# Four low-rank merges as one 128-row product each, with the outer factor's remainder moved between partitions

## Chip, cores, metric

The kernel runs on one core of one Trainium2 chip. The metric is the device time in microseconds of one execution, taken as the median of the runs shown. Everything is float32 at the interface; products on TensorE use operands split into a rounded part ("hi", type fp32r) and a remainder ("lo", the value less its hi), so that a product of two split operands takes three passes: hi times hi, lo times hi, hi times lo.

## What is computed

The input `x` has 8 batches of 128 tokens of 128 features. Two layers follow each other, each added to its input.

The first layer is a mixture of four experts and a shared one, each a 128 to 512 to 128 network with a tanh-gelu, with expert weights per batch from a small gate. The second is a low-rank adaptation per batch:

```python
c = layernorm(ada_emb) * ln_gamma + ln_beta
w = gelu(c @ W1 + bias1) @ W2 + bias2
a1, b1, a2, b2 = [t.reshape(B, D, R) for t in jnp.split(w, 4, axis=-1)]   # R = 8
u = jnp.einsum('btd,bdr->btr', x, a2)
mid = gelu(x @ base_down + jnp.einsum('btr,blr->btl', u, b2))
v = jnp.einsum('blr,btl->btr', b1, mid)
out = jnp.einsum('btl,kl->btk', mid, base_up) + jnp.einsum('bkr,btr->btk', a1, v)
return x + out
```

The kernel doesn't apply the rank-8 factors to the tokens. It makes one full 128x128 matrix per batch, WM = base_down + a2 b2^T and WO = base_up^T + b1 a1^T, and multiplies the tokens with these. Building WM and WO from the factors is what is called a merge here.

## The kernel before

**Units of work.** The batches are in two halves of four. A half has five experts, an expert four chunks of 128 hidden columns, so there are 40 chunks, numbered 0 to 39. For a chunk TensorE makes three products into a bank Z (`z_first`, `z_last`, L495, L498, L505), ScalarE applies the gelu (L434) and writes the hi part of the result (L444), VectorE writes the remainder `h_lo` (L830), and TensorE makes three products into a bank Y (`y_product`, L522, L525, L527). Z has four banks: `z_first(i)` waits for the `h_lo` of chunk i-4. The y products run three chunks behind the z products.

**Order by hand.** Each engine has its own written order. TensorE's loop makes z(i), then the side jobs of step i, then y(i-3). The four merges are side jobs of steps 34, 35, 37 and 38. VectorE's loop makes `h_lo` of chunk i, then the side jobs of step i: `adaptive_sum` at 27, `adaptive_split` at 28, `adaptive_left` at 29, and the four `merge_out` at 33, 34, 36 and 37. Between them stand the expert accumulations (L854).

**The factors.** `adaptive` makes all four factors of all batches as one bank S[0], called `lr`: 128 rows, 4x128 columns (a1, b1, a2, b2). A half hf has the rows 64hf to 64hf+63. Its first 32 rows (8 ranks of 4 batches) come from the hi part of the hidden vector and its next 32 from the lo part; four transfers between partitions (L317, `other`) bring each group to the other, and `adaptive_sum` (L886) adds them, so that afterwards both groups of 32 rows hold the full values.

**A merge before.** For half hf, `left` has two planes of 128 rows, zero outside the half. In plane 0 the first 32 rows hold the hi part of the inner factor (brought by a transfer from `lr_hi`, L322) and the next 32 its remainder (L902, `adaptive_left`). Plane 1 has the hi part in the first 32 rows alone, from the same transfer. GpSimd multiplies the outer factor, spread over the four batches, with a mask of the rows that belong to a batch (L402): once with the hi part and once with the remainder, for each of WM and WO. A merge is then two products of 512 columns (L573, L574): plane 0 times the spread hi part, plane 1 times the spread remainder. `merge_out` (L910) adds the fixed matrix. SyncE issues the transfers in the order L317 (four), L322 (two), then the output.

The first merge waits for `left_ok`, `left_in` and two spreads; the second also for bank S[0]. GpSimd, after its four spreads, adds a bias to the first half of `acc` (L360), which the first product with WM (L587) waits for, as it waits for all four `merge_out`.

Of the kernel before, what the change touches and what calls it, by code (L numbers as in the profile page):

```python
# [27 lines left out]
ALU = mybir.AluOpType  # L28
ACT = mybir.ActivationFunctionType
AX = mybir.AxisListType  # L30
F32 = mybir.dt.float32
F32R = mybir.dt.float32r
# [11 lines left out]
def moe_lowrank_kernel(nc, xT_d, w_d, cols_d, rows_d, base_d, W2_d, b2_d, out_d):  # L44
    D, B, T = xT_d.shape
# [6 lines left out]
    Q = QD // D  # L52
# [3 lines left out]
    HALVES = 2  # L56
    HB = B // HALVES
# [4 lines left out]
    HALF_ROWS = HB * R  # L62
# [7 lines left out]
    with ExitStack() as ctx:  # L70
        def sb(name, shape, dt=F32):
            return ctx.enter_context(nc.sbuf_tensor(name, shape, dt))

        def pb(name):
            return ctx.enter_context(nc.psum_tensor(name, [128, 512], F32))

        def sem(name):
            return ctx.enter_context(nc.semaphore(name))
# [64 lines left out]

        summand = sb("summand", [128, QD])
        other = sb("other", [128, QD])
        lr_hi = sb("lr_hi", [128, Q, D], F32R)
        lr_lo = sb("lr_lo", [128, 2, D])
        left = sb("left", [128, HALVES, 2, 2, D], F32R)

        spread = sb("spread", [128, 2, 2, HB, D], F32R)  # L150
        WM = sb("WM", [128, B, 128])
        WO = sb("WO", [128, B, 128])

# [4 lines left out]
        S = [pb(f"S{i}") for i in range(2)]  # L158

        SMALL = S[1]  # L160
        lr = S[0][:].rearrange("p (q d) -> p q d", q=Q)
# [41 lines left out]
        spread_ok = sem("spread_ok")  # L203
# [6 lines left out]
        merge_ok = sem("merge_ok")  # L210
# [37 lines left out]
        lr_hi_ok = sem("lr_hi_ok")  # L248
        lr_lo_ok = sem("lr_lo_ok")
        left_zero = sem("left_zero")  # L250
        left_ok = sem("left_ok")
        left_in = sem("left_in")
        merged = sem("merged")
        lo_ok = sem("lo_ok")
        acc_ok = sem("acc_ok")
# [25 lines left out]

        def half(hf):
            return slice(hf * HB, (hf + 1) * HB)


        PIECES = ((0, HB), (HB, HB + HB // 2), (HB + HB // 2, B))
# [5 lines left out]
        @block.sync  # L292
        def _(sp):
            def load_w(k):
                e, f = ORDER[k // 2], k % 2
                sp.dma_start(w[:, e, f, :], w_d[e, :, f * H:(f + 1) * H]).then_inc(w_in[k], 16)

            sp.dma_start(rows[:], rows_d).then_inc(rows_in, 16)
            sp.dma_start(xT[:, half(0), :], xT_d[:, half(0), :]).then_inc(x_in[0], 16)
            load_w(0)  # L300
            load_w(1)
            sp.dma_start(xT[:, half(1), :], xT_d[:, half(1), :]).then_inc(x_in[1], 16)
            for k in range(2, 2 * NE):
                load_w(k)
            for c in range(2):
                rs = slice(c * R // 2, (c + 1) * R // 2)
                sp.dma_start(W2[:, rs, :], W2_d[:, rs, :]).then_inc(W2_in[c], 16)
            sp.dma_start(base[:], base_d).then_inc(base_in, 16)
            sp.wait_ge(b2_zero, 1)
            for hf in range(HALVES):  # L310
                sp.dma_start(b2[hf * 64:hf * 64 + HALF_ROWS, :],
                             b2_d.unsqueeze(1).broadcast_to([R, HB, QD])).then_inc(b2_in, 16)

            sp.wait_ge(summand_ok, 1)
            for p0 in range(0, 128, 32):
                p1 = p0 + 32 if p0 % 64 == 0 else p0 - 32
                sp.dma_start(other[p0:p0 + 32, :], summand[p1:p1 + 32, :]).then_inc(other_in, 16)  # L317
            sp.wait_ge(left_zero, 1)
            sp.wait_ge(lr_hi_ok, 1)
            for hf in range(HALVES):  # L320
                r0 = slice(hf * 64, hf * 64 + HALF_ROWS)
                sp.dma_start(left[r0, hf].bitcast(F32),  # L322
                             lr_hi[r0, 1:3, :].bitcast(F32).unsqueeze(1).broadcast_to([HALF_ROWS, 2, 2, D])).then_inc(left_in, 16)
            for n, (b0, b1) in enumerate(PIECES):
                sp.wait_ge(o_copied, n + 1)
                sp.dma_start(out_d[:, b0:b1, :], oT[:, b0:b1, :]).then_inc(out_done, 16)
            sp.wait_ge(out_done, 16 * len(PIECES))

        @block.gpsimd
        def _(pool):  # L330
# [25 lines left out]
            def add_bias(hf, src):  # L356

                xs = half(hf)
                for g, (_, p0, n) in enumerate(REGIONS):
                    pool.tensor_tensor(acc[:, xs, p0:p0 + n], src[:, xs, p0:p0 + n],  # L360
                                       br[:, g, xs].unsqueeze(2).broadcast_to([128, HB, n]),
                                       ALU.add).then_inc(xb_ok, 1)
# [17 lines left out]
            for r in range(R):  # L380
                if r == R // 2:
# [6 lines left out]
                pool.tensor_tensor(W2_lo[:, r, :], W2[:, r, :], W2_hi[:, r, :].bitcast(F32),  # L388
                                   ALU.subtract).then_inc(W2_lo_ok, 1)

            pool.memset(left[:].bitcast(F32), 0.0).then_inc(left_zero, 1)
            pool.wait_ge(br_step, 5)
            add_bias(1, xT)

            pool.wait_ge(lr_hi_ok, 1)
            for kind, q in ((0, 3), (1, 0)):
                for part in range(2):
                    src = lr_hi[:, q, :].bitcast(F32)
                    if part == 1:
                        pool.wait_ge(lr_lo_ok, 1)  # L400
                        src = lr_lo[:, q // 3, :]
                    pool.tensor_tensor(spread[:, kind, part], src.unsqueeze(1).broadcast_to([128, HB, D]),  # L402
                                       own.unsqueeze(2).broadcast_to([128, HB, D]),
                                       ALU.mult).then_inc(spread_ok, 1)

# [4 lines left out]
        def _(act):  # L410
# [17 lines left out]
            def gelu(i):  # L428
                _, e, c, _ = unit(i)
                lo, hi = SPAN[e]  # L430
                n = HB * (hi - lo)
                act.wait_ge(z_ok, i + 1)
                b = EB1 + e * NC + c
                nc.scalar.activation(Z[i % NZ][:, 0:n], Z[i % NZ][:, 0:n], ACT.Gelu_apprx_tanh,  # L434
                                     bias=cols[:, b:b + 1]).then_inc(h_ok, 1)

            def hidden_hi(i):
                _, e, _, _ = unit(i)
                lo, hi = SPAN[e]
                n = HB * (hi - lo)  # L440
                act.wait_ge(h_ok, i + 1)
                if i >= NH:
                    act.wait_ge(y_ok, i - NH + 1)
                nc.scalar.activation(h_hi[:, i % NH, 0:n], Z[i % NZ][:, 0:n], ACT.Copy).then_inc(hi_ok, 1)  # L444
# [15 lines left out]
        def _(pe):  # L460
# [39 lines left out]
            def z_last(i):  # L500
                _, e, c, _ = unit(i)
                o, (e, f, ws), (xs, ts) = z_tiles(i)
                if c == 0:
                    wait_split(pe, 2 * ORDER.index(e))
                pe.matmul(o, w_lo[:, e, f, ws], x_hi[:, xs, ts], start=False, stop=True).then_inc(z_ok, 1)  # L505
# [52 lines left out]
            def merge(m):  # L558

                hf, kind = m % 2, m // 2  # L560
                if m == 0:
                    pe.wait_ge(left_ok, HALVES)
                    pe.wait_ge(left_in, 16 * HALVES)
                pe.wait_ge(spread_ok, 2 * (kind + 1))
                if m == 0:
                    pe.wait_ge(wbc_copied, 1)
                elif m == 1:
                    pe.wait_ge(summand_ok, 1)
                else:
                    pe.wait_ge(merged, m - 1)  # L570
                hi, lo = (spread[:, kind, part].rearrange("p b n -> p (b n)") for part in range(2))

                pe.matmul(S[1 - m % 2][:], left[:, hf, 0, 1 - kind, :], hi, start=True, stop=False)  # L573
                pe.matmul(S[1 - m % 2][:], left[:, hf, 1, 1 - kind, :], lo, start=False, stop=True).then_inc(merge_ok, 1)  # L574

            def mid_product(n):
                b0, b1 = PIECES[n]
# [52 lines left out]
        def _(dve):  # L630
# [257 lines left out]

            def adaptive_split():
                dve.wait_ge(lr_ok, 1)  # L890
                nc.vector.tensor_copy(lr_hi[:], lr).then_inc(lr_hi_ok, 1)  # L891
                dve.wait_ge(lr_hi_ok, 1)
                nc.vector.tensor_tensor(lr_lo[:], lr[:, 0:4:3, :], lr_hi[:, 0:4:3, :].bitcast(F32),
                                        ALU.subtract).then_inc(lr_lo_ok, 1)

            def adaptive_left():

                dve.wait_ge(lr_hi_ok, 1)
                dve.wait_ge(left_zero, 1)
                for hf in range(HALVES):  # L900
                    r1 = slice(hf * 64 + HALF_ROWS, hf * 64 + 2 * HALF_ROWS)
                    nc.vector.tensor_tensor(left[r1, hf, 0], lr[r1, 1:3, :], lr_hi[r1, 1:3, :].bitcast(F32),  # L902
                                            ALU.subtract).then_inc(left_ok, 1)

            def merge_out(m):
                hf, kind = m % 2, m // 2
# [41 lines left out]
            for u in range(1, HALVES * NE - 1):  # L948
                i = NC * (u + 1) - 1 + LAG + (u == 1)
# [77 lines left out]
```

## Time and profile before

| | us |
|---|---|
| median of 3 runs | 70.52 |
| lowest, highest | 70.34, 71.82 |
| profiled execution | 70.61 |
| its span, first to last instruction | 68.8 |
| outside the span | 1.81 |
| TensorE busy | 64.5 (94% of the span) |
| VectorE busy | 52.3 (76%) |
| ScalarE busy | 51.3 (75%) |
| GpSimd busy | 38.2 (56%) |

The profile is of one execution. Matmuls overlap: the time that one takes on TensorE is the distance from its start to the next one's, not its duration. DMA-issuing instructions of SyncE are shown as SPq.

### The profile page before, as it was taken

Reading aid. Unit: us, or ns where it says so; the run is one execution under the profiler, and the core shown is the slowest. Engines: PE = TensorE matmul, PEld = TensorE weight load, DVE = VectorE, ACT = ScalarE, POOL = GpSimd, SP = SyncE. Lnnn points to the kernel's source line nnn. Section 1 sums busy time; section 2 is a strip of 40 time slices with the busy share of each in tenths; the row PEclk is TensorE's granted clock in tenths of the full one; section 3 lists DMA queues with packets and bytes.
Section 4 is the critical chain, followed back from the end, with each engine's and each line's share of the span. In section 5 each row is a group of like instructions: output and inputs, shape, how many; then the busy total and the mean of one; then the engine's idle time right before and its main releaser. Section 6 shows DMA issues by size and latency. Waiting matters only on the chain.

```text
span 68.8 us, 1128 instructions
## 1 busy us (share of the span) xinstructions
PE 64.5 (94%) x318; PEld 53.4 (78%) x318; DVE 52.3 (76%) x143; ACT 51.3 (75%) x90; POOL 38.2 (56%) x48
## 2 busy tenths in 40 slices
PE   3998998999999999999999999999999999999940
PEld 3736845687888989999788887878888899999830
DVE  0359799886999997835589885599999869878640
ACT  0836899999999888777667769899998669685400
POOL 6790778999669939999999700000799300000000
PEclk9999999999999999999999999999999999999999
DMA  0988899999999993000000001310030000000034
GB/s 1 257 292 250 299 379 419 445 424 412 387 358 371 414 414 124 10 5 5 0 0 0 0 0 26 89 46 0 0 76 0 0 0 0 0 5 0 0 157 148
DMA packets 3926, 10.00 MB, mean 145 GB/s; under 512 B 520, under 2 KB 1168, under 8 KB 3408
## 3 DMA queue, kind: packets, MB, share of 16 engines
q1 hardware_dynamic: 3040, 6.43, 26.7%
q0 software_dynamic: 720, 3.41, 14.4%
q10 hardware_dynamic: 160, 0.10, 0.5%
q8 instruction: 2, 0.03, 0.2%
q14 instruction: 4, 0.03, 0.1%
HBM read 9.02 MB, written 0.52 MB: 139 GB/s over the span
## 4 chain that ended last, share of the span: by engine, by line
PE 79%; DMA 8%; DVE 5%; SPq 3%; issue 1%
PE Y L527 12%; PE Y L522 11%; PE Y L525 11%; PE Z L498 10%; PE Z L505 10%; PE Z L495 10%; DMA w<-in_w 8%; PE S L553 3%; PE S L554 3%; DVE w_hi L633 2%; DVE h_lo L830 2%; PE Z L596 2%; PE S L574 1%; PE S L573 1%; PE S L596 1%; PE Z L587 1%
## 5 line engine op out<-in xcount | busy, mean ns | idle before, releaser
L434 ACT ACTIVATE Z<-Z,cols 128x512 f32<-128x512 f32 (+1 forms) x40 | 24.2, 605 | 7.5 <-PE Z L505 6.6
L830 DVE TENSOR_TENSOR h_lo<-Z,h_hi 128x512 fp32r<-128x512 f32 (+1 forms) x40 | 24.6, 615 | 6.7 <-ACT h_hi L444 6.1
L444 ACT ACTIVATE h_hi<-Z 128x512 fp32r<-128x512 f32 (+1 forms) x39 | 21.2, 544 | 1.2
L527 PE MATMUL Y<-h_lo,w_hi 128*128 128x512 f32 (+1 forms) x40 | 14.8, 369 | 0.2 <-DVE h_lo L830 0.2
L522 PE MATMUL Y<-h_hi,w_hi 128*128 128x512 f32 (+1 forms) x40 | 14.9, 372 | 0.0
L495 PE MATMUL Z<-x_hi,w_hi 128*128 128x512 f32 (+1 forms) x40 | 14.6, 366 | 0.2 <-DVE w_hi L633 0.2
L498 PE MATMUL Z<-x_lo,w_hi 128*128 128x512 f32 (+1 forms) x40 | 14.6, 366 | 0.0
L525 PE MATMUL Y<-h_hi,w_lo 128*128 128x512 f32 (+1 forms) x40 | 14.5, 364 | 0.0
L505 PE MATMUL Z<-x_hi,w_lo 128*128 128x512 f32 (+1 forms) x40 | 14.5, 367 | 0.0
L353 POOL TENSOR_TENSOR w_lo<-w,w_hi 128x512 fp32r<-128x512 f32 x9 | 11.5, 1290 | 4.2 <-DVE w_hi L633 2.9
L388 POOL TENSOR_TENSOR W_lo<-W,W_hi 128x512 fp32r<-128x512 f32 x8 | 10.1, 1295 | 1.1 <-DMA W_hi<-in_W 1.1
L854 DVE SCALAR_TENSOR_TENSOR acc<-Y,wbc,acc 128x128 f32<-128x128 f32 (+1 forms) x32 | 8.8, 320 | 0.4 <-PE Y L527 0.3
L527 PEld LDWEIGHTS Y<-h_lo,w_hi 128*128 128x128 f32 x40 | 7.5, 188 | 2.0 <-DVE h_lo L830 1.0
L495 PEld LDWEIGHTS Z<-x_hi,w_hi 128*128 128x128 f32 x40 | 7.5, 188 | 1.6 <-issue 0.5
L522 PEld LDWEIGHTS Y<-h_hi,w_hi 128*128 128x128 f32 x40 | 7.5, 188 | 1.5 <-DVE w_hi L633 0.3
L525 PEld LDWEIGHTS Y<-h_hi,w_lo 128*128 128x128 f32 x40 | 7.5, 188 | 1.2
L505 PEld LDWEIGHTS Z<-x_hi,w_lo 128*128 128x128 f32 x40 | 7.5, 188 | 1.2 <-POOL w_lo L353 0.2
L498 PEld LDWEIGHTS Z<-x_lo,w_hi 128*128 128x128 f32 x40 | 7.5, 188 | 1.2
L402 POOL TENSOR_TENSOR spread<-lr_hi,cols 128x512 fp32r<-128x512 f32 x2 | 2.1, 1040 | 9.5 <-DVE lr_hi L891 9.5
L466 PE MATMUL Y<-warm 128*128 128x512 f32 x9 | 4.3, 619 | 1.1 <-DVE warm L922 1.1
L466 PEld LDWEIGHTS Y<-warm 128*128 128x128 f32 x9 | 2.6, 297 | 1.5 <-DVE warm L922 1.1
L553 PE MATMUL S<-W_hi,wide 128*128 128x512 f32 x8 | 3.2, 403 | 0.0
(118 smaller groups left out, 69.4 us busy)
## 6 DMA issues: line engine op xcount, KB each, us to landing
w<-in_w SPq DMA_DIRECT2D x10, 256.0 KB, 5.9
W<-in_W SPq DMA_DIRECT2D x2, 1024.0 KB, 9.6
W_hi<-in_W POOLq DMA_DIRECT2D x2, 1024.0 KB, 9.7
w_hi<-in_w POOLq DMA_DIRECT2D x2, 512.0 KB, 8.4
xT<-in_xT SPq DMA_DIRECT2D x2, 256.0 KB, 3.7
x_hi<-in_xT POOLq DMA_DIRECT2D x1, 256.0 KB, 5.6
other<-summand SPq DMA_DIRECT2D x4, 64.0 KB, 2.0
out<-oT SPq DMA_DIRECT2D x1, 256.0 KB, 2.0
```

Source lines behind the costliest of these rows:

```text
L353: pool.tensor_tensor(w_part(w_lo, k), w_part(w, k), w_part(w_hi, k).bitcast(F32), ALU.subtract).then_inc(w_lo_pool, 1)
L388: pool.tensor_tensor(W2_lo[:, r, :], W2[:, r, :], W2_hi[:, r, :].bitcast(F32), ALU.subtract).then_inc(W2_lo_ok, 1)
L434: nc.scalar.activation(Z[i % NZ][:, 0:n], Z[i % NZ][:, 0:n], ACT.Gelu_apprx_tanh, bias=cols[:, b:b + 1]).then_inc(h_ok, 1)
L444: nc.scalar.activation(h_hi[:, i % NH, 0:n], Z[i % NZ][:, 0:n], ACT.Copy).then_inc(hi_ok, 1)
L495: pe.matmul(o, w_hi[:, e, f, ws], x_hi[:, xs, ts], start=True, stop=False)
L498: pe.matmul(o, w_hi[:, e, f, ws], x_lo[:, xs, ts], start=False, stop=False)
L505: pe.matmul(o, w_lo[:, e, f, ws], x_hi[:, xs, ts], start=False, stop=True).then_inc(z_ok, 1)
L522: pe.matmul(o, w_hi[:, e, 1, ws], h_hi[:, s, 0:n], start=(c == 0), stop=False)
L525: pe.matmul(o, w_lo[:, e, 1, ws], h_hi[:, s, 0:n], start=False, stop=False)
L527: pe.matmul(o, w_hi[:, e, 1, ws], h_lo[:, s, 0:n], start=False, stop=(c == NC - 1)).then_inc(y_ok, 1)
L830: nc.vector.tensor_tensor(h_lo[:, s, 0:n], Z[i % NZ][:, 0:n], h_hi[:, s, 0:n].bitcast(F32), ALU.subtract).then_inc(lo_ok, 1)
L854: ins = nc.vector.scalar_tensor_tensor(out=acc[:, b, lo:hi], in0=y[:, j * n:(j + 1) * n], scalar=wbc[:, b, e:e + 1], in1=acc[:, b, lo:hi], ...
```

## The change

A merge becomes one product over all 128 rows. The hi part of the inner factor is put in three groups of rows instead of two planes: the half's first 32 rows, and also the first 32 rows of the other half. The new tile `factor` holds the outer factor: its hi part in the half's own 64 rows, and its remainder in the other half's first 32 rows, where a transfer from `lr_lo` brings it. So the one product sums hi times hi, lo times hi and hi times lo.

On VectorE `adaptive_split` becomes five instructions (hi part of the inner factors, two hi parts of the outer factors of 64 rows each, two remainders of 64 rows each) in place of two. On SyncE there are two transfers to `factor` and, behind them, four to `left`, 32 rows of 1 KB each, in place of two to `left`. GpSimd still makes four spreads, each now for one half and one kind, from `factor`, and each waits for the transfer of its half. The first merge waits for all four transfers to `left` and for the first spread.

```diff
-        left = sb("left", [128, HALVES, 2, 2, D], F32R)
+        left = sb("left", [128, HALVES, 2, D], F32R)
+        factor = sb("factor", [128, HALVES, 2, D], F32R)
...
+            sp.wait_ge(factor_zero, 1)
+            sp.wait_ge(lr_lo_ok, HALVES)
+            for hf in range(HALVES):
+                sp.dma_start(factor[upper(1 - hf), hf].bitcast(F32), lr_lo[upper(hf)]).then_inc(factor_in[hf], 16)
             sp.wait_ge(left_zero, 1)
             sp.wait_ge(lr_hi_ok, 1)
             for hf in range(HALVES):
-                r0 = slice(hf * 64, hf * 64 + HALF_ROWS)
-                sp.dma_start(left[r0, hf].bitcast(F32),
-                             lr_hi[r0, 1:3, :].bitcast(F32).unsqueeze(1).broadcast_to([HALF_ROWS, 2, 2, D])).then_inc(left_in, 16)
+                for rows_to in (upper(hf), upper(1 - hf)):
+                    sp.dma_start(left[rows_to, hf].bitcast(F32), lr_hi[upper(hf)].bitcast(F32)).then_inc(left_in, 16)
...
+            pool.memset(factor[:].bitcast(F32), 0.0).then_inc(factor_zero, 1)
             pool.memset(left[:].bitcast(F32), 0.0).then_inc(left_zero, 1)
...
-            pool.wait_ge(lr_hi_ok, 1)
-            for kind, q in ((0, 3), (1, 0)):
-                for part in range(2):
-                    src = lr_hi[:, q, :].bitcast(F32)
-                    if part == 1:
-                        pool.wait_ge(lr_lo_ok, 1)
-                        src = lr_lo[:, q // 3, :]
-                    pool.tensor_tensor(spread[:, kind, part], src.unsqueeze(1).broadcast_to([128, HB, D]),
+            pool.wait_ge(factor_ok, HALVES)
+            for kind in range(2):
+                for hf in range(HALVES):
+                    pool.wait_ge(factor_in[hf], 16)
+                    pool.tensor_tensor(spread[:, kind, hf],
+                                       factor[:, hf, 1 - kind, :].bitcast(F32).unsqueeze(1).broadcast_to([128, HB, D]),
...
                 if m == 0:
                     pe.wait_ge(left_ok, HALVES)
-                    pe.wait_ge(left_in, 16 * HALVES)
-                pe.wait_ge(spread_ok, 2 * (kind + 1))
+                    pe.wait_ge(left_in, 32 * HALVES)
+                pe.wait_ge(spread_ok, m + 1)
...
-                pe.matmul(S[1 - m % 2][:], left[:, hf, 0, 1 - kind, :], hi, start=True, stop=False)
-                pe.matmul(S[1 - m % 2][:], left[:, hf, 1, 1 - kind, :], lo, start=False, stop=True).then_inc(merge_ok, 1)
+                pe.matmul(S[1 - m % 2][:], left[:, hf, 1 - kind, :], spread[:, kind, hf].rearrange("p b n -> p (b n)"),
+                          start=True, stop=True).then_inc(merge_ok, 1)
...
             def adaptive_split():
                 dve.wait_ge(lr_ok, 1)
-                nc.vector.tensor_copy(lr_hi[:], lr).then_inc(lr_hi_ok, 1)
-                dve.wait_ge(lr_hi_ok, 1)
-                nc.vector.tensor_tensor(lr_lo[:], lr[:, 0:4:3, :], lr_hi[:, 0:4:3, :].bitcast(F32),
-                                        ALU.subtract).then_inc(lr_lo_ok, 1)
+                nc.vector.tensor_copy(lr_hi[:], lr[:, 1:3, :]).then_inc(lr_hi_ok, 1)
+                dve.wait_ge(factor_zero, 1)
+                for hf in range(HALVES):
+                    h = slice(hf * 64, hf * 64 + 2 * HALF_ROWS)
+                    nc.vector.tensor_copy(factor[h, hf], lr[h, 0:4:3, :]).then_inc(factor_ok, 1)
+                for hf in range(HALVES):
+                    h = slice(hf * 64, hf * 64 + 2 * HALF_ROWS)
+                    dve.wait_ge(factor_ok, hf + 1)
+                    nc.vector.tensor_tensor(lr_lo[h], lr[h, 0:4:3, :], factor[h, hf].bitcast(F32),
+                                            ALU.subtract).then_inc(lr_lo_ok, 1)
```

`upper(hf)` is the first 32 rows of half hf, `lower(hf)` the next 32.

## Rows read from the trace of the kernel before

**Rows 1.** The page: busy time of each engine, and granted clock by slices.

```profile
PE 64.5 (94%) x318; PEld 53.4 (78%) x318; DVE 52.3 (76%) x143; ACT 51.3 (75%) x90; POOL 38.2 (56%) x48
...
PEclk9999999999999999999999999999999999999999
```

**Rows 2.** Waits of TensorE over the whole span: us in total, times, longest us.

```profile
PE Y L466 <- DVE warm L922: 1.1, 1, 1.1
PE Z L495 <- DVE w_hi L633: 0.2, 1, 0.2
PE Y L527 <- DVE h_lo L830: 0.2, 1, 0.2
```

**Rows 3.** Timeline of TensorE, 51 to 60 us: start us, us, instruction.

```profile
51.54 0.39 PE L527 MATMUL Y<-h_lo,w_hi 128*128 128x512 f32 x1
...
52.71 0.40 PE L527 MATMUL Y<-h_lo,w_hi 128*128 128x512 f32 x1
...
53.43 0.39 PE L573 MATMUL S<-spread,left 128*128 128x512 f32 x1
53.66 0.39 PE L574 MATMUL S<-spread,left 128*128 128x512 f32 x1
53.89 0.39 PE L522 MATMUL Y<-h_hi,w_hi 128*128 128x512 f32 x1
...
58.84 0.39 PE L573 MATMUL S<-spread,left 128*128 128x512 f32 x1
59.07 0.40 PE L574 MATMUL S<-spread,left 128*128 128x512 f32 x1
59.30 0.32 PE L522 MATMUL Y<-h_hi,w_hi 128*128 128x344 f32 x1
```

**Rows 4.** Timeline of VectorE, 47 to 51 us: also idle time before and its releaser.

```profile
47.86 0.68 DVE L891 CAST lr_hi<-S 128x512 fp32r<-128x512 f32 x1
48.58 0.43 DVE L893 TENSOR_TENSOR lr_lo<-S,lr_hi 128x256 f32<-128x256 f32 x1
48.92 0.68 DVE L830 TENSOR_TENSOR h_lo<-Z,h_hi 128x512 fp32r<-128x512 f32 x1
49.63 0.88 DVE L902 TENSOR_TENSOR left<-S,lr_hi 32x256 fp32r<-32x256 f32 x2
50.54 0.69 DVE L830 TENSOR_TENSOR h_lo<-Z,h_hi 128x512 fp32r<-128x512 f32 x1
```

**Rows 5.** Timeline of SyncE's queue, whole span, in part.

```profile
41.58 2.49 SPq L317 DMA_DIRECT2D other<-summand  x4
48.64 1.31 SPq L322 DMA_DIRECT2D left<-lr_hi  x2
```

**Rows 6.** Issues by line: ns min/median/max, first and last start us.

```profile
L317 SPq DMA_DIRECT2D other<-summand x4: 588/590/591, 41.6 to 43.5; - x4
L322 SPq DMA_DIRECT2D left<-lr_hi x2: 598/634/669, 48.6 to 49.4; - x2
L311 SPq DMA_DIRECT2D b<-in_b x2: 677/760/842, 9.1 to 10.0; - x2
L326 SPq DMA_DIRECT2D out<-oT x3: 344/369/373, 64.9 to 66.7; - x3
```

**Rows 7.** Tile `left`: from a transfer's issue to its landing.

```profile
DMA to landing us min/median/max: 2.0/2.0/2.1
```

**Rows 8.** Timeline of GpSimd, 48 to 54 us.

```profile
48.62 1.04 POOL L402 TENSOR_TENSOR spread<-lr_hi,cols 128x512 fp32r<-128x512 f32 x1 [9.50 <-DVE lr_hi L891]
...
51.62 1.04 POOL L402 TENSOR_TENSOR spread<-lr_lo,cols 128x512 fp32r<-128x512 f32 x1
52.62 1.33 POOL L360 TENSOR_TENSOR acc<-acc,br 128x168 f32<-128x168 f32 x3
```

**Rows 9.** Timeline of TensorE from its first product on, and the first product with WM.

```profile
1.06 3.36 PE L466 MATMUL Y<-warm 128*128 128x512 f32 x7 [1.06 <-DVE warm L922]
...
6.39 0.39 PE L498 MATMUL Z<-x_lo,w_hi 128*128 128x512 f32 x1
6.62 0.40 PE L495 MATMUL Z<-x_hi,w_hi 128*128 128x512 f32 x1
...
61.21 1.05 PE L587 MATMUL S<-acc,WM 128*128 128x128 f32 x8
```

More of the change, by code:

```diff
@@ L145, in moe_lowrank_kernel @@
         other = sb("other", [128, QD])
-        lr_hi = sb("lr_hi", [128, Q, D], F32R)
+        lr_hi = sb("lr_hi", [128, 2, D], F32R)
         lr_lo = sb("lr_lo", [128, 2, D])
-        left = sb("left", [128, HALVES, 2, 2, D], F32R)
-        spread = sb("spread", [128, 2, 2, HB, D], F32R)
+        left = sb("left", [128, HALVES, 2, D], F32R)
+        factor = sb("factor", [128, HALVES, 2, D], F32R)
+        spread = sb("spread", [128, 2, HALVES, HB, D], F32R)
         WM = sb("WM", [128, B, 128])
@@ L252, in moe_lowrank_kernel @@
         left_in = sem("left_in")
+        factor_zero = sem("factor_zero")
+        factor_ok = sem("factor_ok")
+        factor_in = [sem(f"factor_in{i}") for i in range(HALVES)]
         merged = sem("merged")
@@ L283, in half, with upper, lower @@
             return slice(hf * HB, (hf + 1) * HB)
+        def upper(hf):
+            return slice(hf * 64, hf * 64 + HALF_ROWS)
+        def lower(hf):
+            return slice(hf * 64 + HALF_ROWS, hf * 64 + 2 * HALF_ROWS)
         PIECES = ((0, HB), (HB, HB + HB // 2), (HB + HB // 2, B))
@@ L570, in merge @@
                     pe.wait_ge(merged, m - 1)
-                hi, lo = (spread[:, kind, part].rearrange("p b n -> p (b n)") for part in range(2))
-                pe.matmul(S[1 - m % 2][:], left[:, hf, 0, 1 - kind, :], hi, start=True, stop=False)
-                pe.matmul(S[1 - m % 2][:], left[:, hf, 1, 1 - kind, :], lo, start=False, stop=True).then_inc(merge_ok, 1)
+                pe.matmul(S[1 - m % 2][:], left[:, hf, 1 - kind, :], spread[:, kind, hf].rearrange("p b n -> p (b n)"),
+                          start=True, stop=True).then_inc(merge_ok, 1)
             def mid_product(n):
@@ L900, in adaptive_left @@
                 for hf in range(HALVES):
-                    r1 = slice(hf * 64 + HALF_ROWS, hf * 64 + 2 * HALF_ROWS)
-                    nc.vector.tensor_tensor(left[r1, hf, 0], lr[r1, 1:3, :], lr_hi[r1, 1:3, :].bitcast(F32),
-                                            ALU.subtract).then_inc(left_ok, 1)
+                    nc.vector.tensor_tensor(left[lower(hf), hf], lr[lower(hf), 1:3, :],
+                                            lr_hi[lower(hf)].bitcast(F32), ALU.subtract).then_inc(left_ok, 1)
             def merge_out(m):
```

## Prediction

> **What bounds the kernel now.** I read the busy times first: TensorE is busy 64.5 us of a span of 68.8, no other engine over 52.3 [rows 1]. Then TensorE's waits: after the wait at its very start only two are listed, of 0.2 us each, and none is at a merge [rows 2]. So around the merges a product taken off TensorE is time taken off the span, and a wait put in front of TensorE is time added to it. Last I read the timelines of the four other queues that feed a merge, for when each operand is ready and when TensorE comes to it. That second number is the measure of everything below: the first merge starts at 53.43 us [rows 3].
>
> How much room do the operands have today? SyncE issues the two transfers to `left` from 48.64 us on, in 1.31 us altogether; the second begins at about 48.64 + 1.31 - 0.6 = 49.3 and lands 2.0 us later, at 51.4 [rows 5 to 7]. The first two of the four spreads on GpSimd, one microsecond apart from 48.62 on, are done at about 50.7 [rows 8]. Both are 2 us or more ahead of 53.43, which is why no wait shows. The change makes this path longer.
>
> **What it removes on TensorE.** Each merge is two products, whose starts lie 0.23 us apart (53.43, 53.66, 53.89; the last merge 58.84, 59.07, 59.30) [rows 3]. One of two goes, in four merges: 4 x 0.23 = 0.92 us, all of it on the bounding engine, so -0.92.
>
> **What it puts on VectorE.** The step begins at 47.86 [rows 4]. The hi part of the inner factors is now a cast of 128x256 in place of 128x512. The 128x256 instruction before (the remainder, L893) lasts 0.43 us, and the next one starts 0.34 after it [rows 4]. Behind it come two casts of 64x256 and two subtractions of 64x256. No instruction of 64 rows stands in these rows; the nearest are the two of 32 rows (L902), which together take 0.88 us, with the next at 50.54: 0.45 each, start to start, so they don't overlap the next as L893 does [rows 4]. I take the price of the 32-row ones for each change of start row and the 0.34 where the start row stays: the first cast begins at 47.86 + 0.34 = 48.20, then 48.66, 49.12, 49.58, and the second subtraction ends at 50.01. With 0.34 throughout it would end at 47.86 + 4 x 0.34 + 0.43 = 49.65. This end is when SyncE may go on. Before, SyncE started 0.10 us after the cast of `lr_hi` ended (48.54 to 48.64) [rows 4, 5]; so the first new issue is at 50.11 (49.75 at the low end).
>
> The Trainium skill has a rule for this (VectorE: DVE Perf Modes, section on two Vector instructions with no wait between them): an instruction whose input or output starts in another group of 32 partitions than the last one's begins only when all earlier ones are finished. It counts here for 64-row instructions, which no row shows: by it the last subtraction ends at 50.01, if it didn't hold for them at 49.65, which is 0.36 us less in the sum.
>
> What waits behind it on VectorE: `h_lo` of chunk 29 moves from 48.92 to 50.04, by 1.1 us, and that of chunk 30 from 50.54 to about 51.7. TensorE reads them at 51.54 and 52.71; they end, moved, at about 50.7 and 52.35 [rows 3, 4]. So 0.9 and 0.35 us of cover are left and I cost it at nothing. If that cover were gone, the delay would stand in front of the first merge, which waits longer anyway (next part), and would be swallowed there.
>
> **What it puts on SyncE.** Six transfers in place of two, and the four that the first merge waits for are the last four of them. An issue costs 0.59 us for a 32-row transfer between partitions (four to `other`; start to start (2.49 - 0.59) / 3 = 0.63), 0.60 and 0.67 for the two to `left` [rows 5, 6]. The lowest bound is 0.37 for the output transfers, with 0.05 between them 0.42; the highest 0.76 for the two of bias rows, 0.80 start to start [rows 6]. I take 0.64, since the four to `other` are 32 rows from partitions to partitions, as the new ones are. The sixth issue starts at 50.11 + 5 x 0.64 = 53.31 and lands 2.0 us later [rows 7], at 55.3. Half the bytes should not help: the four to `other` and the two to `left` have the same 64 KB, and the output ones with 256 and 128 KB cost less to issue than either [rows 6]. TensorE comes to the merge at 53.43 and waits 55.3 - 53.43 = 1.9 us. The bounds: 49.75 + 5 x 0.42 + 2.0 = 53.85, a wait of 0.4; and 50.11 + 5 x 0.80 + 2.1 = 56.2, a wait of 2.8.
>
> **What it does on GpSimd.** One more clearing, but of halved `left`: the same bytes in 37 to 38 us, ten microseconds before use. The spreads start when the first transfer to `factor` has landed, 50.11 + 2.0 = 52.1, and the first is done at 53.15, the fourth at 56.2 [rows 7, 8]. The first merge needs only the first spread, so it is earlier than the last transfer to `left`; the second needs that of 54.2, and comes after the first. The bias addition of 1.33 us ends at about 57.5, and TensorE needs it at 61.21 [rows 8, 9]. Nothing.
>
> **What is late next.** While TensorE waits at the first merge, ScalarE and VectorE finish what they have: VectorE's `merge_out` of this merge stands behind `h_lo` of chunk 33 and holds back that of chunk 34, exactly as far behind the merge as today. Later merges have no new late operand. Nothing gives the wait back, as TensorE has no other wait to the end of the y products [rows 2].
>
> **Sum.** -0.92 + 1.9 = +1.0 us. The profiled execution of 70.61 becomes 71.6; the median lies 0.09 below it, so 71.5.
>
> **Rivals.** *Cheap issues, not slower.* If the issues of these small transfers follow one another as the output's do (0.42 us), the sixth lands at 50.11 + 2.1 + 2.0 = 54.2, the wait is 0.8, and the sum -0.1; with the low end of VectorE too, the wait is 0.4 and the sum -0.5: 70.0 to 70.4. It decides when the sixth landing is before 53.43 + 0.92 = 54.35, that is for an issue distance under 0.45 us. For it speaks only that these issues are of fewer bytes; against it the four to `other` at 0.63. *The transfers are hidden altogether.* Then it is -0.92: 69.6. That would want all landings by 53.43, an issue distance of 0.26, less than any row. The Trainium skill (DMA: Bandwidth & Descriptors, section on issuing engines not being separate queues) calls the time to initiate a DMA on the sequencer usually small relative to the DMA itself. By this, with issues at no cost, it would be this rival; the trace doesn't agree, as an issue is 0.59 of 2.0 us. *Dear issues.* At 0.80 apart the wait is 2.8 and the sum +1.9: 72.4. *The clock falls in the wait.* The granted clock is at its 2.4 GHz level in all slices [rows 1], and nothing in the middle of this kernel shows a pause of 1.9 us. But the first seven products, after 1.06 us of idleness, take 3.36 us, 0.48 each against 0.23 later [rows 9], as at 1.2 GHz, though the page's slices show the full level there too [rows 1]. If the products after the wait did so for as long as at the start (1.06 to 6.39, 5.3 us), half of it is lost: +2.6, at 74.1.
>
> **How the numbers follow.** Forecast with a wait of 1.2 to 2.5 us: 0.71. Cheap issues 0.14, hidden 0.03, dear issues 0.08, clock 0.04. The range of 8 in 10: it leaves out hidden and the lower part of the cheap case below, the clock and the extreme of the dear case above: 70.4 to 72.4. Two per cent of the median, about what a measurement of this kernel can tell from no change, is 1.4 us: faster needs below 69.1, which no case reaches by its centre (0.01). Slower needs over 71.9, a wait over 2.3 us or an issue distance over about 0.73: the clock, the dear case and the upper part of the forecast, 0.20. The rest, 0.79, is within.
>
> **What would show it.** TensorE's waits should list one of about 1.9 us in front of the merge, released by a transfer to `left`; its start should lie at about 55.3, that of the next product 0.23 later. SyncE should show six issues from 50.1 on, 0.64 apart. VectorE should end the second subtraction at 50.0. GpSimd's idle time before the first spread should end at 52.1, on a transfer. The merges should have four products, not eight. The prediction is wrong if the six issues overlap, if a transfer lands in much less than 2.0 us, or if TensorE waits anywhere else behind the merge.

## The result: about 1.0 to 1.4 us slower, 2% at the edge of what can be told

The changed kernel has a median of 72.85 us (71.92 to 73.48) against 70.70 (70.34 to 71.82) for the kernel before. The ratio is 1.0198, with an interval of [1.0129, 1.0267]. This ratio and all others leave out slow executions, those over 1.5% above the fastest of the same kernel: of the changed kernel here 73.41 and 73.48 us, which leaves 71.92 and 72.29, with a median of 72.1. Two later series, on two chips, gave 1.0143 [1.0106, 1.0180] and 1.0155 [1.0102, 1.0209]. The forecast was 71.5, or 1.014. All three intervals lie above 1, so the change makes the kernel slower; whether by 2% is open in the first and third series, and denied by the second, whose interval ends at 1.0180.

The first profiled execution of the changed kernel took 73.41 us and was disturbed in two places (a slow transfer and a late start, both treated below), so the mechanism is read here in a later profile of the same kernel, `after_third` (71.53).

**Profile after.** These are TensorE's waits in `after_third`, in the form of [rows 2]: us in total, times, longest us.

```profile
PE S L583 <- DMA left<-lr_hi: 1.5, 1, 1.5
PE Y L478 <- DVE warm L937: 1.1, 1, 1.1
PE Z L507 <- DVE w_hi L643: 0.4, 1, 0.4
PE Y L539 <- DVE h_lo L840: 0.2, 1, 0.2
```

There is one new wait, in front of the first merge (now L583), and what ended it is a transfer to `left`. The other three are in the first stage of the kernel. The timeline of TensorE shows its size; compare [rows 3].

```profile
53.36 0.32 PE L517 MATMUL Z<-x_hi,w_lo 128*128 128x344 f32 x1
55.16 0.47 PE L583 MATMUL S<-spread,left 128*128 128x512 f32 x1 [1.48 <-DMA left<-lr_hi]
55.47 0.40 PE L534 MATMUL Y<-h_hi,w_hi 128*128 128x512 f32 x1
...
56.65 0.40 PE L583 MATMUL S<-spread,left 128*128 128x512 f32 x1
56.89 0.32 PE L534 MATMUL Y<-h_hi,w_hi 128*128 128x344 f32 x1
...
59.98 0.39 PE L583 MATMUL S<-spread,left 128*128 128x512 f32 x1
```

A product of 344 columns hands over after 0.16 us, so without the wait the merge would start at 53.52. It starts at 55.16: 1.64 us late. The product behind it comes 0.31 later, where a merge that didn't wait has 0.24 (56.65 to 56.89); the restart costs another 0.07. Each merge is one product now, not two. (Its inner operand fills three groups of 32 rows: the hi part in two of them, the remainder in the third.)

The timelines of VectorE, SyncE and GpSimd in the same execution, which answer to [rows 4, 5, 8]:

```profile
47.95 0.41 DVE L901 CAST lr_hi<-S 128x256 fp32r<-128x256 f32 x1
48.28 0.87 DVE L905 CAST factor<-S 64x256 fp32r<-64x256 f32 x2
49.18 0.88 DVE L909 TENSOR_TENSOR lr_lo<-S,factor 64x256 f32<-64x256 f32 x2
50.08 0.69 DVE L840 TENSOR_TENSOR h_lo<-Z,h_hi 128x512 fp32r<-128x512 f32 x1
...
50.15 1.14 SPq L331 DMA_DIRECT2D factor<-lr_lo  x2
51.39 2.44 SPq L336 DMA_DIRECT2D left<-lr_hi  x4
...
52.37 4.04 POOL L413 TENSOR_TENSOR spread<-factor,cols 128x512 fp32r<-128x512 f32 x4 [13.12 <-DMA factor<-lr_lo]
```

The last remainder ends at 50.06, the first issue follows at 50.15, the sixth begins at 51.39 + 2.44 - 0.59 = 53.24. Issue and landing of the transfers to `left`, as in [rows 6, 7]:

```profile
L336 SPq DMA_DIRECT2D left<-lr_hi x4: 535/590/596, 51.4 to 53.2; - x4
...
DMA to landing us min/median/max: 1.8/1.9/2.3
```

So the last lands at 55.0 to 55.1, and TensorE starts at 55.16. The first spread, ready at about 53.4 (52.37 + 1.04), is not what it waits for.

**The account.** To leave out what happens in the stages before the change, I count from the first issue to `other` (41.58 before [rows 5]; 41.66 here) to the end of the span, and call this the tail: 68.8 - 41.58 = 27.22 us before, 69.7 - 41.66 = 28.04 here, +0.82. The terms give 1.64 + 0.07 - 0.92 = +0.79.

### The profile page after: what moved, and what is told of

Its sections match the earlier page's. It is cut to its first block, busy times and chain, and to the rows that moved or that the text cites. A ratio compares the mean times of both kernels' runs of the same rounds, so it can differ in the third digit from the quotient of the medians.

```text
span 71.6 us, 1130 instructions
## 1 busy us (share of the span) xinstructions
PE 66.0 (92%) x314; PEld 54.7 (76%) x314; DVE 53.6 (75%) x146; ACT 51.3 (72%) x90; POOL 38.4 (54%) x49
## 4 chain that ended last, share of the span: by engine, by line
PE 63%; DVE 13%; DMA 8%; SPq 6%; issue 4%; ACT 2%; DVEq 0%
PE Z L507 8%; PE Z L517 8%; PE Z L510 8%; PE Y L534 7%; PE Y L539 7%; PE Y L537 7%; PE Y L478 6%; DMA other<-summand 5%; DVE h_lo L840 4%; DVE br L813 3%; DMA left<-lr_hi 3%; SPq L327 2%; SPq L336 2%; PE Z L606 2%; PE S L583 2%
## 5 line engine op out<-in xcount | busy, mean ns | idle before, releaser
L507 PE MATMUL Z<-x_hi,w_hi 128*128 128x512 f32 (+1 forms) x40 | 15.4, 386 | 0.0
L510 PE MATMUL Z<-x_lo,w_hi 128*128 128x512 f32 (+1 forms) x40 | 15.4, 384 | 0.0
L517 PE MATMUL Z<-x_hi,w_lo 128*128 128x512 f32 (+1 forms) x40 | 15.2, 384 | 0.0
L413 POOL TENSOR_TENSOR spread<-factor,cols 128x512 fp32r<-128x512 f32 x4 | 4.0, 1040 | 13.2 <-DMA factor<-lr_lo 13.2
L507 PEld LDWEIGHTS Z<-x_hi,w_hi 128*128 128x128 f32 x40 | 8.0, 201 | 1.7 <-issue 0.5
L510 PEld LDWEIGHTS Z<-x_lo,w_hi 128*128 128x128 f32 x40 | 8.0, 199 | 1.3
L478 PE MATMUL Y<-warm 128*128 128x512 f32 x9 | 4.9, 681 | 1.1 <-DVE warm L937 1.1
L583 PE MATMUL S<-spread,left 128*128 128x512 f32 x4 | 1.7, 414 | 1.7 <-DMA left<-lr_hi 1.7
```

Source lines behind the costliest of these rows:

```text
L478: pe.matmul(Y[0][:].rearrange("p (a n) -> p a n", n=128), warm[:], warm[:].unsqueeze(1).broadcast_to([128, 4, 128]), start=True, stop=True)
L507: pe.matmul(o, w_hi[:, e, f, ws], x_hi[:, xs, ts], start=True, stop=False)
L510: pe.matmul(o, w_hi[:, e, f, ws], x_lo[:, xs, ts], start=False, stop=False)
```

## The experiments

All kernels were timed beside the kernel before. Ratios below 1 are faster than it.

### The changed kernel twice more

> The changed kernel once more. Theory A (the first merge waits for six transfers issued one after another behind the last remainder): in the profile one wait of TensorE in front of the first merge on a transfer to left, of 1.2 to 1.8 us, and a time 0.5 to 1.5 us above the kernel before. In the first profile VectorE also waited 1.1 us for a transfer to other, one of the four having taken 3.8 us to land instead of 2.0. If that was one execution's accident, all four land in 2.0 us here, that wait is not there, and TensorE's waits for h_lo before the merge are gone too. Rival B (it belongs to the changed kernel): it is there again.

Measured: 1.0143 [1.0106, 1.0180], executions of 71.43, 71.46, 71.60 and 73.36. The profiled one is the 73.36, and two things in it differ from the forecast. First, one transfer to `other` took 3.5 us and VectorE waited for it, as rival B had it:

```profile
DVE S L896 <- DMA other<-summand: 1.0, 1, 1.0
```

Second, TensorE's clock. These are windows: stretch, its us, the busy us and instructions of PE, PEld, DVE, ACT and POOL, then the granted clock, the DMA share and GB/s.

```profile
52.00:55.50 3.50, 1.70 (x8) 0.92 (x6) 3.30 (x9) 1.96 (x4) 2.69 (x3) 0.98 0.19 50
55.50:58.70 3.20, 3.11 (x8) 2.70 (x9) 1.11 (x2) 0.17 (x1) 2.63 (x5) 0.50 0.00 0
58.70:61.00 2.30, 2.30 (x15) 2.23 (x14) 1.98 (x6) 1.88 (x5) 0.00 (x0) 0.98 0.00 0
```

From 55.5 to 58.7 the granted clock is 0.50, which is 1.2 GHz instead of 2.4. It fell at the end of the pause, about 0.2 us before the merge, and the products show it:

```profile
55.59 0.77 PE L583 MATMUL S<-spread,left 128*128 128x512 f32 x1 [1.71 <-DMA left<-lr_hi]
56.15 0.63 PE L534 MATMUL Y<-h_hi,w_hi 128*128 128x512 f32 x1
56.58 0.63 PE L537 MATMUL Y<-h_hi,w_lo 128*128 128x512 f32 x1
57.01 0.63 PE L539 MATMUL Y<-h_lo,w_hi 128*128 128x512 f32 x1
```

They are 0.43 us apart instead of 0.23. At half speed, 3.1 us of such work cost about 1.5 us more than at full speed. The mean clock of an execution suggests how often this happened: of the twelve of the changed kernel, two have 0.976 (this one and the 73.48 of the first series, which has no profile), the other ten 0.995 or more.

> The changed kernel a third time, beside the next three. In its two profiles so far one transfer to other took 3.5 and 3.8 us to land, where it took 2.0 in the kernel before and in three variants, and VectorE waited 1.0 to 1.1 us for it. Theory A1 (an accident of these two executions): 2.0 us here, no wait of VectorE for it, a wait of TensorE at the first merge of about 1.4 us and no wait for h_lo, about 0.6 us above before in the part behind the first transfer to other. Theory A2 (it happens in this kernel as a rule): 3.5 us again.

Measured: 1.0155 [1.0102, 1.0209]. All four transfers to `other` landed in 2.0 us, VectorE had no wait for them, TensorE none for the `h_lo` of chunks 29 and 30. This is A1 for this execution; the tail is +0.82, a little above the 0.6 expected, since the wait is 1.64 and not 1.4. That the slow landing is an accident is not shown: see the end.

### One part alone: VectorE's five instructions

```diff
-                nc.vector.tensor_copy(lr_hi[:], lr).then_inc(lr_hi_ok, 1)
-                dve.wait_ge(lr_hi_ok, 1)
-                nc.vector.tensor_tensor(lr_lo[:], lr[:, 0:4:3, :], lr_hi[:, 0:4:3, :].bitcast(F32), ...)
+                nc.vector.tensor_copy(lr_hi[:, 1:3, :], lr[:, 1:3, :]).then_inc(lr_hi_ok, 1)
+                for hf in range(HALVES):   # h: the half's 64 rows
+                    nc.vector.tensor_copy(lr_hi[h, 0:4:3, :], lr[h, 0:4:3, :]).then_inc(outer_ok, 1)
+                for hf in range(HALVES):
+                    dve.wait_ge(outer_ok, hf + 1)
+                    nc.vector.tensor_tensor(lr_lo[h], lr[h, 0:4:3, :], lr_hi[h, 0:4:3, :].bitcast(F32), ...)
```

> The kernel before with one part of the change alone: adaptive_split in five instructions of VectorE (inner hi parts, two outer hi parts of 64 rows, two remainders of 64 rows), merges, transfers and spreads as before. Theory A: the last remainder ends about 1.0 us later, h_lo of chunks 29 and 30 too, and nothing waits: within 0.2 us of the kernel before. Rival B: TensorE waits for h_lo of these chunks, 0.3 to 0.8 us more.

Measured: 1.0036 [1.0004, 1.0069], 0.25 us, just outside theory A's 0.2. In the trace the tail is 69.3 - 42.08 = 27.2 us, as before, and no wait of TensorE stands near these chunks, so rival B's wait isn't there. Without the transfers queued behind them, VectorE's late instructions cost nothing in the trace; where the 0.25 us of the ratio comes from is open.

### One part alone: the row of issues

Four spare transfers in the kernel before, after the five-instruction split, ahead of the two to `left`; their target is read by nothing. Merges keep two products.

```diff
             sp.wait_ge(left_zero, 1)
+            sp.wait_ge(lr_lo_ok, HALVES)
+            for k in range(2):
+                for hf in range(HALVES):
+                    to = slice((1 - hf) * 64, (1 - hf) * 64 + HALF_ROWS)
+                    sp.dma_start(spare[to, k], lr_lo[hf * 64:hf * 64 + HALF_ROWS]).then_inc(spare_in, 16)
             sp.wait_ge(lr_hi_ok, 1)
```

> The kernel before with the five-instruction split and four spare transfers of 32 rows of 1 KB, issued behind the last remainder and ahead of the two to left; nothing reads what they bring. Its merges keep two products. So it has the wait of the change without its saving. Theory A: a wait of TensorE for left of 1.2 to 1.9 us, and a time above the changed kernel by the four products, 0.9 us (1.9 above before). Rival D (the loss of the changed kernel comes from its merges or spreads, not from the row of issues): within 0.5 us of the kernel before.

Measured: 1.0284 [1.0211, 1.0358], 2.0 us above before. The first merge starts at 55.60 and its product behind 0.31 later:

```profile
53.56 0.32 PE L514 MATMUL Z<-x_hi,w_lo 128*128 128x344 f32 x1
55.60 0.47 PE L582 MATMUL S<-spread,left 128*128 128x512 f32 x1 [1.72 <-issue]
55.91 0.40 PE L583 MATMUL S<-spread,left 128*128 128x512 f32 x1
```

It is 1.88 us late (55.60 less 53.72). Rival D falls: the row of issues behind the late remainder gives the loss, with the old merges and spreads. Against the changed kernel of the same series it is (1.0284 - 1.0155) x 70.8 = 0.9 us slower by the ratios. The tails differ by 1.19 (71.1 - 41.87 = 29.23 against 28.04): 0.24 of it is the longer wait (1.88 against 1.64), and the 0.95 left is what four products of 0.23 are worth. One of its four executions took 74.69 us, with a mean clock of 0.977; the others took 72.38 to 72.99, with 1.000.

### More of it: eight issues

Two spare transfers between those to `factor` and those to `left` of the changed kernel.

```diff
+            for hf in range(HALVES):
+                sp.dma_start(spare[upper(1 - hf), 0], lr_lo[upper(hf)]).then_inc(spare_in, 16)
             sp.wait_ge(left_zero, 1)
             sp.wait_ge(lr_hi_ok, 1)
```

> The changed kernel with two spare transfers of 32 rows put between those to factor and those to left: eight issues behind the last remainder instead of six. Theory A: the wait at the first merge grows by two issue distances, 1.2 us, and the time by the same. If a longer pause of TensorE makes its clock fall, as in one profiled execution of the changed kernel, where the products behind the wait came 0.43 us apart until the next merge, the profile shows that again, and the time grows by up to 1.5 us more.

Measured: 1.0590 [1.0539, 1.0640], 4.2 us above before and 3.1 above the changed kernel. The merge is at 56.73 where TensorE was free at 53.55:

```profile
53.39 0.32 PE L522 MATMUL Z<-x_hi,w_lo 128*128 128x344 f32 x1
56.73 0.47 PE L588 MATMUL S<-spread,left 128*128 128x512 f32 x1 [3.02 <-POOL spread L418]
...
57.58 0.63 PE L544 MATMUL Y<-h_lo,w_hi 128*128 128x512 f32 x1
58.00 0.49 PE L512 MATMUL Z<-x_hi,w_hi 128*128 128x344 f32 x1
58.29 0.49 PE L515 MATMUL Z<-x_lo,w_hi 128*128 128x344 f32 x1
```

It is 3.18 late, 1.54 more than with six issues: two issue distances are 1.22, and about 0.2 to 0.3 comes from a slow transfer to `other` (3.4 us), for which VectorE waited 0.31 in this execution. Behind the wait, products of 344 columns come 0.29 apart instead of 0.16, from 57.3 to 60.7. That is half speed for 3.4 us, 1.7 us lost, and 1.5 + 1.7 = 3.2 stands against the 3.1 measured. All four executions lie within 74.61 to 75.16 and all four have a mean clock of 0.977, so this one is no exception: a longer wait is paid twice here. (The profile names GpSimd's spread as releaser. The fourth spread ended at 56.7, but the merge wants the first alone; the last transfer to `left`, issued at 54.76, lands 1.8 to 1.9 us later, at about 56.6.)

### The cover restored: merges later

```diff
-                    34: [lambda: merge(0)], 35: [lambda: merge(1)], 37: [lambda: merge(2)], 38: [lambda: merge(3)],
+                    36: [lambda: merge(0)], 37: [lambda: merge(1)], 38: [lambda: merge(2)], 39: [lambda: merge(3)],
```

with `merge_out` at 35 to 38 on VectorE.

> The changed kernel with the four merges at steps 36, 37, 38, 39 of TensorE's loop instead of 34, 35, 37, 38, and merge_out one step ahead of each as before; transfers untouched. TensorE comes to the first merge about 2.3 us later. Theory A: the wait in front of it is 0 to 0.4 us and the time is 0.4 to 0.9 us below the kernel before. Rival B: as long as TensorE waits for h_lo or for the fixed matrices' additions, the time is at or above that of before.

Measured: 0.9983 [0.9947, 1.0019], 0.1 us below the kernel before and short of theory A's 0.4 to 0.9. TensorE came to the first merge at 55.54 and didn't wait for it, but it waited for the last `merge_out` in front of the first product with WM, much as rival B had it:

```profile
PE S L597 <- DVE WO L925: 0.2, 1, 0.2
```

The loss of the change is gone, (1.0143 - 0.9983) x 70.7 = 1.1 us by the ratios. Of the gain of 0.92 from the products, 0.37 is left in the trace (a tail of 68.4 - 41.55 = 26.85 against 27.22): that product starts 0.39 late (60.68, where the product ahead of it, begun at 60.13, hands over at 60.29), which is most of what is missing. The interval of the ratio includes 1, so a gain over the kernel before isn't shown.

### The order of the issues

SyncE first issues the two to `left` of half 0, which need only the cast of `lr_hi`, then the two to `factor`, then the two to `left` of half 1; the second merge waits for these.

```diff
+            sp.wait_ge(left_zero, 1)
+            sp.wait_ge(lr_hi_ok, 1)
+            load_left(0)
+            sp.wait_ge(factor_zero, 1)
+            sp.wait_ge(lr_lo_ok, HALVES)
             for hf in range(HALVES):
                 sp.dma_start(factor[upper(1 - hf), hf].bitcast(F32), lr_lo[upper(hf)]).then_inc(factor_in[hf], 16)
+            load_left(1)
...
+                if m < 2:
+                    pe.wait_ge(left_in[hf], 32)
```

> The changed kernel with SyncE's six transfers in another order: the two to left of half 0 first (they need only the hi part, ready about 1.7 us before the remainders), then the two to factor, then the two to left of half 1, and the second merge alone waits for the last two. Theory A: the operands of the first merge are ready about 2 us earlier, the wait is gone or under 0.4 us, and the time is 0.5 to 0.9 us below the kernel before (about 70.0 against 70.7). Rival B (what costs is VectorE's five instructions with the late h_lo, or something behind the merge): the wait goes and the time stays at or above that of before.

> The changed kernel with SyncE's new order once more, with more rounds, as its ratio of 0.9964 [0.9929, 0.9999] lies above the 0.99 that its trace suggests (no wait at the merges, the part behind the first transfer to other 0.67 us shorter than before). Theory A: a ratio of 0.990 to 0.994, and in the trace no wait. Rival E: 0.996 or above again, with the trace as before.

Measured: 0.9964 [0.9929, 0.9999], then, with more rounds, 0.9926 [0.9883, 0.9968]. The list of waits names none at a merge in either trace, but the timeline of the first shows a short one:

```profile
53.34 0.32 PE L520 MATMUL Z<-x_hi,w_lo 128*128 128x344 f32 x1
53.67 0.48 PE L587 MATMUL S<-spread,left 128*128 128x512 f32 x1
53.98 0.39 PE L537 MATMUL Y<-h_hi,w_hi 128*128 128x512 f32 x1
```

The merge starts 0.17 us later than the 53.50 at which TensorE was free, and the product behind it comes 0.31 later. The first spread, which ended at about 53.4, is the last of its operands, so it is the likely cause. The tail is 68.2 - 41.65 = 26.55, so -0.67, which is 0.17 + 0.08 - 0.92; in the second trace the merge is 0.16 late and the tail is 69.0 - 42.44 = 26.56, the same. Theory A of the first run holds for the wait (under 0.4 us), while that ratio is worth 0.25 us, less than the 0.5 to 0.9 expected. Rival B falls, as the kernel is faster than before. The second ratio is in theory A's range, but its interval reaches 0.9968 and the two intervals overlap, so rival E is not excluded by the ratios; the tail is the stronger evidence.

### VectorE's two instructions back

The outer hi parts go to `factor` by GpSimd, which is idle then.

```diff
+                nc.vector.tensor_copy(lr_hi[:], lr).then_inc(lr_hi_ok, 1)
+                dve.wait_ge(lr_hi_ok, 1)
+                nc.vector.tensor_tensor(lr_lo[:], lr[:, 0:4:3, :], lr_hi[:, 0:4:3, :].bitcast(F32), ...)
...
+            pool.wait_ge(lr_hi_ok, 1)
+            pool.wait_ge(factor_zero, 1)
+            for hf in range(HALVES):   # h: the half's 64 rows
+                pool.tensor_copy(factor[h, hf].bitcast(F32), lr_hi[h, 0:4:3, :].bitcast(F32)).then_inc(factor_ok, 1)
```

> The changed kernel with adaptive_split in two instructions of VectorE again (one cast of all four factors, one subtraction), while GpSimd, idle at that time, copies the outer hi parts of each half into factor. All six transfers in the order of the change. VectorE's last remainder ends about 1.0 us earlier, so the six issues start 1.0 us earlier. Theory A: the first merge waits 1.0 us less than in the changed kernel, and the time is 0.9 to 1.1 us below it, near the kernel before (within 0.4 us). Rival C (the wait is set by GpSimd's spreads or by the landing of transfers whatever their start): less than 0.4 us below the changed kernel.

Measured: 1.0004 [0.9965, 1.0044], 1.1 us below the changed kernel of the same series. The row of issues starts at 48.84, 1.3 us earlier than in `after_third`, 0.3 of which was there already at the first issue to `other` (41.33 against 41.66). The first merge starts at 53.85 where TensorE was free at 53.18: 0.67 late, 0.97 less than in the changed kernel. Rival C falls.

### Both corrections

> The two corrections together: adaptive_split in two instructions of VectorE with GpSimd's copies into factor, and SyncE's order left of half 0, factor, left of half 1. The first merge's last operand, the first spread, should be ready at about 52.5 us against TensorE's arrival at 53.2 to 53.5, and h_lo of chunks 29 and 30 is no later than in the kernel before. Theory A: no wait of TensorE at any merge, and the four products taken off show in full: 0.7 to 0.9 us below the kernel before, a ratio of about 0.988. Rival E (what a product gives on TensorE is taken back elsewhere behind the merges): a ratio above 0.994.

Measured: 0.9881 [0.9835, 0.9928], 69.74 against 70.82. The merges in its timeline:

```profile
53.22 0.32 PE L525 MATMUL Z<-x_hi,w_lo 128*128 128x344 f32 x1
53.38 0.39 PE L592 MATMUL S<-spread,left 128*128 128x512 f32 x1
53.60 0.39 PE L542 MATMUL Y<-h_hi,w_hi 128*128 128x512 f32 x1
```

The merge starts 0.16 us behind the product ahead of it and holds TensorE for 0.22: no wait, no restart. The tail is 67.9 - 41.52 = 26.38 us, 0.84 less than before. Rival E falls, and this version beats both kernels, the one before by 1.2%.

## Why the prediction was right, and where it was not

**TensorE's four products, -0.92.** Right: 0.95 us between the tails of `extra_four` and the changed kernel when the longer wait is taken off, 0.84 in the kernel with no wait.

**VectorE.** The end of the last remainder was put at 50.01 and is 50.06. The two casts of 64 rows take 0.87 us together and the two subtractions 0.88, with no overlap where the start row changes; where it stays, the next starts 0.33 us behind a cast of 0.41 us. This agrees with the rule of the Trainium skill that the prediction cites (VectorE: DVE Perf Modes, section on two Vector instructions with no wait between them), here for 64 rows. The 1.0 us that this adds in front of the issues is shown by `pool_factor`, the cover of `h_lo` by `split_five`.

**SyncE's issues.** The distance was put at 0.64; the first to the sixth issue span 53.24 - 50.15 = 3.09 us, so 0.62. The landing of a 32 KB transfer is 1.8 to 1.9 for most, not 2.0. The rival of cheap issues (0.42 apart) falls with the distance, and so does that of hidden transfers. The Trainium skill (DMA: Bandwidth & Descriptors, section on issuing engines not being separate queues) calls the time to initiate a DMA usually small relative to the DMA itself. The trace doesn't agree: one issue is 0.59 us and six take 3.7, against 1.8 for one landing.

**The wait, 1.9.** It is 1.64, and 1.71 with the restart. The sum of +1.0 is +0.8 in an undisturbed trace. The mechanism is as forecast and the term is 0.24 too large, from small parts: five distances are 3.09 and not 3.2, the last landing is 1.92 (55.16 - 53.24) and not 2.0, and TensorE comes at 53.52 and not at 53.43, while the first issue is 0.04 later than forecast. The restart, 0.07, was not in the sum: the next product was put 0.23 behind the merge and comes 0.31 behind.

**The clock, chance 0.04.** This is the step that was misjudged. I argued only that no pause of this length stood in the trace, and gave it almost nothing. By its mean the clock fell in two of twelve executions of the changed kernel; one of them is profiled and shows it at the merge. There the price was 1.5 us and not the 2.6 I took from the kernel's start, as it lasted 3.1 us and not 5.3. It is not what the ratio measures: in the executions that give the ratio the mean clock is 0.995 or more. One such execution (73.48) and the first profiled one (73.41, which lost its time elsewhere) put the median of the first series at 72.85, above my range; its other two have 72.1, within it.

**GpSimd, nothing.** Right: the first spread is ready at 53.4, the bias addition ends at 57.7.

**Not seen at all: the slow transfer to `other`.** In 3 of 12 profiles (both disturbed ones of the changed kernel and `eight_issues`) one of the four took 3.4 to 3.8 us instead of 2.0. Each time VectorE's addition starts when that landing would end if it was the last of the four. The addition stands at the same place in VectorE's order in both kernels, a microsecond after the usual landing (46.5 before), so such a landing would make VectorE wait in the kernel before too; but there the merge's operands have 2 us more. In the changed kernel VectorE waited 0.3 to 1.1 us, and counted from the first issue to `other` the row of issues began 0.2 to 0.6 us later than in `after_third` (8.70, 8.81 and 9.09 us against 8.49), in a chain that has no room up to the merge. So the change doesn't only add a wait; it gives the chain's accidents nothing to hide behind. That the kernel before would hide them is argued, as none of its profiles had one.

What stays open: why the transfer is slow in some executions, and whether the changed kernel makes it more frequent. `after_third` is the same code as two of the three and had none, and no run tried to provoke it. Open too is the first profiled execution's late start: its products of 512 columns came 0.43 us apart until 10.3 us, in the kernel before 0.23 apart from 6.4 on [rows 9]. That put its first issue to `other` at 42.97 instead of 41.58, ahead of anything that the change touches. The granted clock recorded for that stretch is 1.00, so the trace doesn't tell the cause.

## What to carry to other kernels

Count the transfers that a wait stands behind, not their bytes: each issue between partitions takes its 0.6 us on the queue in turn, and the wait ends with the last one's landing. Before giving up a change that saves time on the bounding engine, order the transfers by when their sources are ready and give each consumer its own semaphore; here that, with two instructions of VectorE instead of five, turned a ratio of 1.014 to 1.020 into 0.988. And compare the arrival of the bounding engine with the landing of the last operand: the 2 us between them were the room that this change spent.

## What the runs showed of the hardware that was not expected

- TensorE's granted clock fell to 0.50 (1.2 GHz) in one profiled execution in which a merge started 2.03 us after the product ahead of it (53.56 to 55.59), shortly before that merge, and 3.1 us of work ran at it; in three others (`after_third` with 1.80, `after` with 2.03, `extra_four` with 2.04 us) it didn't fall. Where the merge started 3.34 us after (53.39 to 56.73, `eight_issues`) it fell 0.6 us behind the merge's start, for 3.4 us. The length of the pause alone doesn't tell the first cases apart.
- Restarting after a wait costs TensorE 0.07 us: the next product comes 0.31 behind the first instead of 0.23 or 0.24.
- A transfer of 32 KB between partitions costs as much to issue (0.59 us) as one of 64 KB, and lands in 1.8 to 1.9 us instead of 2.0; single ones took up to 2.5 (`left_first`).
